# One-hots of a group's destinations by one compare, and a slot per tile in the inner loop

## The diff under test

A static group's three narrow one-hots are written by one two-tensor compare, of a constant table (each of 1024 numbers four times in a row) with four neighbouring keys broadcast over it; the group's index is innermost, so TensorE reads its weights at a stride of four elements. The keys that it compares with are a table of f16 near keys, four consecutive tiles' keys at each tile, that ScalarE writes one tile of destinations ahead, in one of two buffers; VectorE no longer lowers the keys. The inner loop takes four tiles a pass in two halves: one compare for two tiles (stride two), two wide one-hots, with a semaphore per tile towards TensorE and one per half back. VectorE's loop over destinations is unrolled by two. The diff without its declarations:

```diff
@@ -50,8 +50,11 @@
 assert ET_USED * P >= 50000
 NOWHERE = 4095
 GT = 3
-THIRD, THIRD_BITS = 171, 9
-assert all(n * THIRD >> THIRD_BITS == n // GT for n in range(ET))
+KEYS = 4
+MORE = 4
+MORE_BITS = 2
+XT = ET_USED + 8
+assert GT <= KEYS and MORE == 1 << MORE_BITS
 RING = 4
 WBUF = 4
 STAGE = WPT
@@ -197,8 +200,12 @@
             assert words[0] <= 13312
             return work[:, words[0] - n:words[0]]
-        src_hots = area((RING + 1) * GT * 196).bitcast(F16).rearrange("p (r g c) -> p r g c", r=RING + 1, g=GT)
-        dst_hots = area((RING + 1) * GT * P // 2).bitcast(F16).rearrange("p (r g c) -> p r g c", r=RING + 1, g=GT)
+        src_hots = area(RING * GT * 196).bitcast(F16).rearrange("p (r g c) -> p r g c", r=RING, g=GT)
+        dst_hots = area(RING * KEYS * P // 2).bitcast(F16).rearrange("p (r c g) -> p r c g", r=RING, g=KEYS)
+        src_more = area(MORE * 196).bitcast(F16).rearrange("p (g c) -> p g c", g=MORE)
+        dst_more = area(MORE * P // 2).bitcast(F16).rearrange("p (h c i) -> p h c i", h=2, i=MORE // 2)
+        iota_keys = area(WPT * P * KEYS // 2).bitcast(F16).rearrange("p (c g) -> p c g", g=KEYS)
+        near_keys = area(2 * XT * KEYS // 2).bitcast(F16).rearrange("p (b t g) -> p b t g", b=2, g=KEYS)
         iota_row = area(200).bitcast(F16)
         low_of, key_of = area(ET), area(ET)
         stage = area(STAGE * 200).bitcast(F16).rearrange("p (r c) -> p r c", r=STAGE)
@@ -299,11 +309,15 @@
             pool.memset(ranges[:, NW:NW + WPT, :], 1).then_inc(consts_set, 1)
             pool.memset(one16[:, :], 1.0).then_inc(consts_set, 1)
             pool.memset(zero16[:, :], 0.0).then_inc(consts_set, 1)
+            pool.iota(key_base[:, :], [[-WPT * P, NT]], base=0, channel_multiplier=0,
+                      allow_small_or_imprecise_dtypes=True).then_inc(consts_set, 1)
+            pool.iota(iota_keys, [[1, WPT * P], [0, KEYS]], base=0, channel_multiplier=0,
+                      allow_small_or_imprecise_dtypes=True).then_inc(consts_set, 1)
             pool.wait_ge(reach_set, 1)
             pool.partition_all_reduce(reach_all, reach_1, P, RMAX).then_inc(reach_set, 1)
             pool.wait_ge(ranges_set, 4)
             pool.memset(AT[:, :, SQ * SC:NP], 0.0).then_inc(consts_set, 1)
-            pool.wait_ge(consts_set, 10)
+            pool.wait_ge(consts_set, 12)
             for d in range(NT):
                 for q in range(WPT):
                     pool.wait_ge(rows_landed[q], 16 * (d + 1))
@@ -347,76 +361,75 @@
             dve.wait_ge(turned, 1)
             dve.tensor_copy(low_of, prep_ps[:, 0, :]).then_inc(ranges_set, 1)
             dve.wait_ge(turned, 2)
-            dve.tensor_scalar(key_of, prep_ps[:, 1, :], float(WPT * P), None, ALU.add).then_inc(ranges_set, 1)
+            dve.tensor_copy(key_of, prep_ps[:, 1, :]).then_inc(ranges_set, 1)
             dve.wait_ge(reach_set, 2)
             then(dve.tensor_scalar(lo_f, reach_all[:, NW:2 * NW], -1.0, float(ET), ALU.mult, ALU.add))
             then(dve.tensor_tensor(n_f, reach_all[:, 0:NW], lo_f, ALU.subtract))
-            then(dve.tensor_scalar(n_f, n_f, 1.0, float(GT - 1), ALU.max, ALU.add))
-            then(dve.tensor_scalar(n_i, n_f, float(THIRD), None, ALU.mult))
-            dve.tensor_scalar(ranges[:, 0:NW, 0], n_i, THIRD_BITS, None,
+            then(dve.tensor_scalar(n_i, n_f, float(GT), float(2 * MORE - GT - 1), ALU.max, ALU.add))
+            dve.tensor_scalar(ranges[:, 0:NW, 0], n_i, MORE_BITS, None,
                               ALU.logical_shift_right).then_inc(ranges_set, 1)
-            dve.tensor_scalar(ranges[:, 0:NW, 1], lo_f, float(ET - GT), None, ALU.min).then_inc(ranges_set, 1)
+            dve.tensor_scalar(ranges[:, 0:NW, 1], lo_f, float(XT - KEYS), None, ALU.min).then_inc(ranges_set, 1)
             dve.wait_ge(ranges_set, 4)
+            dve.wait_ge(consts_set, 11)
             more = dve.alloc_register("dve_more")
             tile = dve.alloc_register("dve_edge_tile")
-            range_regs = [dve.alloc_register(f"dve_range_{n}") for n in range(2 * WPT)]
+            range_regs = [[dve.alloc_register(f"dve_range_{b}_{n}") for n in range(2 * WPT)] for b in range(2)]
             dve.reg_mov(more, 0)
-            last_n, last_lo = dve.alloc_register("dve_last_n"), dve.alloc_register("dve_last_lo")
-
-            def hots(ring, q, first, key_wait=None):
-
-                for g in range(GT):
-                    dve.tensor_scalar(src_hots[:, ring, g, 0:SC], iota_row[:, 0:SC], low_of[:, bass.ds(first + g, 1)],
-                                      None, ALU.is_equal)
-                    if g == 0 and key_wait is not None:
-                        dve.wait_ge(based, key_wait)
-                    last = dve.tensor_scalar(dst_hots[:, ring, g, :], iota_row[:, 0:P],
-                                             key_of[:, bass.ds(first + g, 1)], float(-q * P), ALU.subtract,
-                                             ALU.is_equal)
-                return last
-
-            def load_ranges(d):
-                dve.load(range_regs, ranges[0:1, bass.ds(d * WPT, WPT), :].rearrange("p w r -> p (w r)"))
+            def wide(hots, t):
+
+                return dve.tensor_scalar(hots[:, 0:SC], iota_row[:, 0:SC], low_of[:, bass.ds(t, 1)], None, ALU.is_equal)
+
+            def narrow(hots, b, q, t, count):
+
+                return dve.tensor_tensor(hots, iota_keys[:, q * P:(q + 1) * P, 0:count],
+                                         near_keys[:, b, bass.ds(t, 1), 0:count].to_broadcast([P, P, count]),
+                                         ALU.is_equal)
+
+            def load_ranges(d, b):
+                dve.load(range_regs[b], ranges[0:1, bass.ds(d * WPT, WPT), :].rearrange("p w r -> p (w r)"))
             def statistics(d):
                 dve.wait_ge(x_in, d * 16 + 16)
                 dve.bn_stats(stats[:, bass.ds(d, 1), :].rearrange("p a s -> p (a s)"), x_tile).then_inc(stats_set, 1)
-            def lower_keys(d):
-                dve.wait_ge(hots_ready, d * WPT + 1)
-                dve.wait_ge(more_ready, dve.snap(more, min_val=0, max_val=NW * (ET // GT + 1)) + 1)
-
-                dve.tensor_scalar(key_of[:, 0:ET_USED], key_of[:, 0:ET_USED], -float(WPT * P), None,
-                                  ALU.add).then_inc(based, 1)
-
-            def block(d, q, n, lo):
-                n = dve.snap(n, min_val=1, max_val=ET // GT + 1)
-                first = dve.snap(lo, min_val=0, max_val=ET - GT)
+            def block(d, b, q):
+                n = dve.snap(range_regs[b][2 * q], min_val=1, max_val=XT // MORE + 1)
+                first = dve.snap(range_regs[b][2 * q + 1], min_val=0, max_val=XT - KEYS)
+                if q == 0:
+                    dve.wait_ge(keys_near, d + 1)
                 dve.wait_ge(win_ready, d * WPT + (q + 1))
-                hots(q % RING, q, first, None if q else d + 1).then_inc(hots_ready, 1)
+                narrow(dst_hots[:, q % RING, :, :], b, q, first, KEYS)
+                for g in range(GT):
+                    last = wide(src_hots[:, q % RING, g, :], first + g)
+                last.then_inc(hots_ready, 1)
                 with dve.If(n > 1):
-                    dve.reg_mov(tile, lo)
+                    dve.reg_add(tile, range_regs[b][2 * q + 1], GT)
                     with dve.Fori(1, n):
-                        dve.reg_add(tile, tile, GT)
-                        c = dve.snap(more, min_val=0, max_val=NW * (ET // GT + 1))
-                        dve.wait_ge(more_free, c + 1)
-                        hots(RING, q, dve.snap(tile, min_val=GT, max_val=ET - GT)).then_inc(more_ready, 1)
+                        c = dve.snap(more, min_val=0, max_val=NW * (XT // MORE + 1))
+                        at = dve.snap(tile, min_val=GT, max_val=XT - MORE)
+                        for half in range(2):
+                            dve.wait_ge(more_free[half], c + 1)
+                            narrow(dst_more[:, half, :, :], b, q, at + 2 * half, MORE // 2)
+                            for g in (2 * half, 2 * half + 1):
+                                wide(src_more[:, g, :], at + g).then_inc(more_ready[g], 1)
+                        dve.reg_add(tile, tile, MORE)
                         dve.reg_add(more, more, 1)
-            dve.sem_inc(more_ready, 1)
-            dve.sem_inc(hots_ready, 1)
-            dve.load(range_regs, ranges[0:1, 0:WPT, :].rearrange("p w r -> p (w r)"))
-            with dve.Fori(0, NT) as d:
-                lower_keys(d)
-                for q in range(WPT - 1):
-                    block(d, q, range_regs[2 * q], range_regs[2 * q + 1])
-                dve.reg_mov(last_n, range_regs[2 * WPT - 2])
-                dve.reg_mov(last_lo, range_regs[2 * WPT - 1])
-                statistics(d)
-                load_ranges(d + 1)
-                block(d, WPT - 1, last_n, last_lo)
+            def destinations(d, b, last):
+                for q in range(WPT):
+                    if q == WPT - 1:
+                        statistics(d)
```

(59 more changed lines are left out.)

## The program it belongs to

```python
n = x.shape[0]
row, col, norm = _gcn_prep(edge_index, n)          # adds a loop to every node; norm = dinv[row] * dinv[col]
h = jax.nn.relu(_gcn_conv(h, W, b, row, col, norm, n))    # three times
# with, in _gcn_conv:
msg = (x @ W)[col] * norm[:, None]
out = jax.ops.segment_sum(msg, row, num_segments=n)
```

## Baseline

| | before |
|---|---|
| median of three runs (lowest, highest) | 1617.32 us (1616.44, 1617.43) |
| profiled execution: its own time, its span | 1615.96 us, 1614.1 us |
| busy over the span: PE, DVE, ACT | 1411.5, 743.6, 374.5 us |
| 280 to 320 us (many like it): PE, DVE, ACT busy | 27.05, 36.12, 14.45 of 40 us |
| granted TensorE clock from 280 to 320 us | 0.72 |

### One profiled run, no edit

How to read it: one execution, slowest core, us unless ns; L and a number is a source line. 1 busy time by engine, 2 the same in 40 slices (tenths; PEclk the granted TensorE clock), 3 DMA queues, 4 the chain that set the end, 5 groups by cost and what they waited for, 6 DMA issues and landing times. The chain is left out here.

```text
span 1614.1 us, 27134 instructions
## 1 busy us (share of the span) xinstructions
PE 1411.5 (87%) x7937; PEld 899.6 (56%) x7938; DVE 743.6 (46%) x2434; ACT 374.5 (23%) x659; POOL 196.9 (12%) x231
## 2 busy tenths in 40 slices
PE   1566667676899999999999999999999999699996
PEld 0112333333555675555556875555557887589896
DVE  5689999898500271101001430101002777467774
ACT  0012333333100251101001420100002333164452
POOL 1000000000000130000001410000002332324341
PEclk9977776777899999999999999999999999699998
DMA  0011233233301372101113731200206542234441
GB/s 13 10 39 45 76 80 82 79 83 80 84 32 28 94 215 93 63 18 40 37 36 105 202 99 74 81 5 34 72 1 217 180 142 79 72 123 149 139 153 42
DMA packets 131561, 132.99 MB, mean 82 GB/s; under 512 B 11782, under 2 KB 123490, under 8 KB 130347
## 3 DMA queue, kind: packets, MB, share of 16 engines
q1 hardware_dynamic: 127403, 123.65, 25.4%
q0 software_dynamic: 4096, 8.56, 1.7%
HBM read 69.05 MB, written 46.57 MB: 72 GB/s over the span
## 5 line engine op out<-in xcount | busy, mean ns | idle before, releaser
L1051 PE MATMUL banks<-AT,work 128*128 (+2 forms) x3220 | 615.0, 352 | 0.0
L1051 PEld LDWEIGHTS banks<-AT,work 128*128 (+1 forms) x3220 | 312.9, 97 | 300.5
L467 PE MATMUL win_ps<-work 128*128 128x391 f16 x747 | 230.9, 450 | 144.8 <-DVE work L375 105.3
L371 DVE TENSOR_SCALAR work<-work 128x391 f16<-128x391 f16 x747 | 237.2, 317 | 44.8 <-PE win_ps L467 42.5
L759 DVE TENSOR_SCALAR work<-banks,scale 128x446 f32<-128x446 f32 x30 | 20.5, 683 | 508.1 <-PE banks L1057 506.5
L467 PEld LDWEIGHTS win_ps<-work 128*128 128x128 f16 x747 | 64.9, 113 | 228.1 <-DVE work L375 138.4
L375 DVE TENSOR_SCALAR work<-work 128x128 f16<-128x128 f16 x747 | 188.3, 252 | 0.3 <-issue 0.2
L443 ACT ACTIVATE work<-win_ps 128x391 f16<-128x391 f32 x200 | 99.7, 498 | 300.2 <-PE win_ps L467 299.0
L731 POOL TENSOR_TENSOR agg_lo<-work,agg_hi 128x512 fp32r<-128x512 f32 (+3 forms) x75 | 80.9, 1081 | 554.3 <-ACT agg_hi L898 554.3
L883 ACT ACTIVATE work<-banks,scale 128x447 f32<-128x447 f32 (+1 forms) x40 | 25.3, 634 | 528.3 <-PE banks L1057 524.5
L1076 PE MATMUL banks<-w_hi,agg_hi 128*128 128x512 f32 (+1 forms) x250 | 100.8, 403 | 3.3 <-POOL agg_lo L731 3.2
(11 more groups left out here) (206 smaller groups left out, 1592.9 us busy)
## 6 DMA issues: line engine op xcount, KB each, us to landing
AT<-work SPq DMA_DIRECT2D x200, 97.8 KB, 3.2
AT<-in_L_ffn_w SPq DMA_DIRECT2D x16, 1024.0 KB, 5.7
h_dram<-work SPq DMA_DIRECT2D x48, 256.0 KB, 2.5
work<-agg_dram SPq DMA_DIRECT2D x24, 512.0 KB, 4.6
agg_dram<-work SPq DMA_DIRECT2D x40, 223.0 KB, 3.3
work<-h_dram SPq DMA_DIRECT2D x8, 1088.0 KB
agg_dram<-work SPq DMA_DIRECT2D x30, 223.5 KB, 4.3
rows_dram<-AT SPq DMA_DIRECT2D x24, 256.0 KB
```

What stands on the lines that cost most here:

```text
L371: dve.tensor_scalar(src_hots[:, ring, g, 0:SC], iota_row[:, 0:SC], low_of[:, bass.ds(first + g, 1)], None, ALU.is_equal)
L467: return pe.matmul(win_ps[:, q % WBUF, 0:SC], dst_hots[:, ring, g, :], src_hots[:, ring, g, 0:SC], start=first, stop=last, skip_group_chec ...
L1051: pe.matmul(banks[:, c, 0:CS[c + 1] - CS[c]], parts[n % 2][:, part, bass.ds(d, 1), :].rearrange("p a f -> p (a f)"), AT[:, bass.ds(d, 1), ...
```

## Measured

The edit hardly moved the run time (-0.28%).

| | before | after |
|---|---|---|
| median of 20 runs (lowest, highest) | 1616.88 us (1614.79, 1619.83) | 1611.84 us (1609.37, 1616.92) |
| ratio to before, 95% interval | | 0.9972 (0.9965 to 0.998) |
| span of the profiled execution | 1614.1 us | 1609.6 us |
| instructions' DMA queue q14 | 29 packets, 0.24 MB | 99 packets, 0.81 MB |

The change gains 5.0 us (1616.88 - 1611.84) of the 42 that were forecast.

What follows compares the result with a forecast made beforehand. VectorE was taken to mostly bound the adjacency stage, from 26 to about 412 us. Steady windows give 20 us and the inner loop 22 us, 42 us in sum, so 1575 us, between 1555 and 1602.

Steps and rivals of the forecast that it cites:

- the sum's term for the steady windows: Adjacency stage, steady windows: compare saves 25 us, key rewrites moved to ScalarE 10 us; 20 us of the 35 counted.
- the 35 that the forecast counted for VectorE alone: VectorE's adjacency-stage saving before TensorE takes part back: 25 us from about 170 windows, 10 us from 24 key rewrites.
- The inner loop: Windows with more tiles: two halves overlap the engines, a four-tile pass takes about 1.9 us; first windows give 22 us.
- The other side that was feared: Adjacency stage: compare at f32's pace, stride-four weights load slowly; plain windows lose 0.1 us, about 1625 us; slower 0.08.

## Review

### Why the prediction failed

The forecast was 1575 us, 42 us less than before; the change took 1611.84 us against 1616.88 (ratio 0.9972, 0.9965 to 0.998), a gain of 5.0 us and outside the range of 1555 to 1602. The direction held, the size didn't.

**The main cause: VectorE's loop, unrolled by two, no longer stays in the engine, and each jump back fetches it again.** The loop went from 275 to 478 instructions, counted in the built program. In the profile after, the queue that brings instructions has 99 packets of about 8 KB instead of 29 (66 of the 70 would be six for each of 11 jumps back, and the trace has six in the pair of tiles from 282.25 to 307.17 us), and at each jump VectorE stands still twice, 4.18 and 1.68 us at the one near 289 us. With the loop rolled back to one tile of destinations a pass, and all else of the change kept, the kernel took 1561.41 us with 29 packets, 50 us less, and two of its tiles had one packet. With nothing but the unrolling put into the kernel before, it took 1665.14 us, 48 us more, with 99 packets. And a rolled loop lengthened to 416 instructions by code that never runs took 1714.6 us with 151 packets, with a stall in every tile; some 22 us of its 153 over the rolled loop are the skipped branches themselves. So the length does it, not the unrolling as such nor the new compare. The Trainium skill's page "Runtime: NRT & Kernel Launch", section "Instruction fetch mechanics", says that a taken branch to a target outside the window of two 16 KiB pages makes the engine wait for a DMA fetch. The traces agree in kind: packets and a stall at each jump back. The page gives 512 instructions as the size for most engines, and here 416 already failed; how a loop lies on the pages' borders no run shows.

**The step that failed** is the sum's term for the steady windows, a gain of 20 us: the unrolling by two got no price in it, with no reason given. In its place, the steady windows lost 18 us. VectorE's statistics, one operation per tile of destinations, mark the pace: between the marks of the fourth and the last tile the work took 246.4 us before (151.88 to 398.29), 264.1 after (129.51 to 393.64), and 214.7 with the loop rolled (127.68 to 342.40). The rest of the term was right in kind. The forecast put the compare of 512 f16 elements at some 0.33 us of pitch, and it measured 0.34 (288.97 to 289.31 us) and 420 ns in all, about twice the pace of the f32 row that the forecast started from (414 ns for 256 elements, in an operation that also reads PSUM). The plain window fell from about 1.2 to 1.03 us, and the key rewrites on ScalarE took 1.62 us each, with TensorE's waits for ScalarE up only from 2.0 to 5.7 us. Without the unrolling the term would have been 32 us: near the 35 that the forecast counted for VectorE alone, of which it let TensorE take back 15.

**A second term was missing: the start.** The constant table that the compare uses came from one GpSimd iota of 4096 elements, 8.67 us, during which a VectorE operation of 0.46 us took 8.82 us. The one-hots began at 34.15 instead of 26.33 us. With the table written by ScalarE instead, the kernel took 1603.59 us, 8.3 us less, and with the loop rolled as well 1553.39 us. The forecast said nothing about the start. The Trainium skill's page "SBUF — State Buffer", section "SBUF: two separate sides", says that GpSimd and VectorE share a pair of ports under an exclusive lock: between a GpSimd operation and a VectorE operation in a mode that takes two ports, the one that starts first keeps the pair for its whole instruction and the other waits. The 8.82 us agree, though no run shows in which mode the VectorE operation ran, or tells the lock from another tie between the two engines.

**The inner loop was right in kind and too small in size.** The forecast was 1.9 us for a pass of four tiles and, from some 25 passes, a gain of 22 us in the first windows. A pass took 1.59 us in the one shown (1.45 to 1.81 in the first window), and the stretch from the first one-hot to the first tile's mark fell from 61.3 to 33.2 us (26.33 to 87.65 before, 34.15 to 67.38 after), 28 us. The 22 do not follow from the forecast's own prices: the traces have 22 passes of three in that stretch before and 18 of four after, and 22 x 2.67 - 18 x 1.9 is 24.5 us; 25 passes would make it about 30.

**The other side that was feared did not come**: a compare at f32's pace and slow loads of the weights that TensorE reads at a stride of four. The compare took 0.34 us of pitch, and a load of weights took 119 ns in the mean after and 113 before, while the mean of the products that they serve fell from 445 to 418 ns.

The sum as it fell out, by the marks: 28 us from the inner loop, 8 lost at the start, 2 gained up to the fourth tile, 18 lost from there on, where the stalls outweigh the gain: 28 - 8 + 2 - 18 = 4 (4.7 with the decimals: 398.29 - 393.64 at the last mark), where 5.0 was measured.

### What to carry to other kernels

Count the instructions of a loop before unrolling it, those that are skipped too: here loops of 240 and 275 instructions stayed in VectorE, and those of 416, 478, 548 and 576 cost it microseconds at every jump back. The signs are more packets on the instruction queue and "issue" idle time ahead of the first operation after the jump. And price one-off set-up too: here a GpSimd operation of 8.67 us, beside VectorE's work on the path to the first result, cost 8.3 us.

### What the runs showed of the hardware that was not expected

- A loop fetched anew costs more than one hole: 4.18 and 1.68 us at a jump back in the change, 2.80 and 1.15 us at one with the unrolling alone. The second is mostly put down to TensorE, though the ring of four left VectorE free to go on. The wait ahead of a tile's last window grew as well, from 0.38 to 1.01 us in the change.
- The holes are not lost in full: a pair of tiles takes 6.4 us more with a jump back in it than two undisturbed tiles of the same kernel (25.0 in the mean against 9.3 each), which would be 70 us for 11 jumps, but rolling the loop gave back 50, as its tiles take 9.95 us. Why they take longer than 9.3 no run shows.
- Code that is never run counts: 20 skipped one-hots a window made the kernel with the rolled loop 153 us slower, from 1561.41 to 1714.6 us (part of it the branch itself, 0.11 us a window).
- A GpSimd iota of 4096 f16 elements takes 8.67 us, eighteen times the 0.47 us of one of 400, and stretched a VectorE operation from 0.46 to 8.82 us.
